# GpSimd's last two residual adds wait for VectorE's gate values

## The chip, the cores and the metric

The kernel runs on one core of one Trainium2 chip. The metric is the device time of one execution in microseconds (us). Five engines run side by side and meet only through semaphores: TensorE (PE, matmuls), VectorE (DVE), ScalarE (ACT), GpSimd (POOL) and SyncE (SP, here a queue of DMA issues). Each engine works through its own instructions in the order of the program.

## What is computed

32 sequences of 128 tokens with 128 features go through an attention-like pooling and then through a layer of eight experts. Cut to what matters:

```python
attn_in = tanh(einsum('bsd,da->bsa', hidden, W1) + b1)
scores = einsum('bsa,a->bs', attn_in, v)
p = softmax(where(mask, scores[:, None, :], -1e30))       # mask: by the type of the sequence
xf = (einsum('bjl,bld->bjd', p, hidden) / cnt).reshape(-1, 128)   # 4096 pooled rows
gate = (tanh(xf @ gate_w.T) + 1.0) * 0.5                  # 4096 x 8
vals, idx = top_k(gate.T, 512)                            # each expert takes its 512 best tokens
y = layernorm(xf[idx], ln_gamma, ln_beta)
o = gelu(y @ fc1.T + b1s) @ fc2.T + b2s                   # per expert
out = x + xf;  out[idx] += o * vals                       # residual, then scatter-add
```

## The kernel before

The kernel is written by hand for five engines; every order in it is the order of the code, and every wait is a semaphore.

**Pooling.** The 32 batches go in eight groups of four (`NG`, `G`). For each group PE makes the exponents' arguments and, after ACT's exponential, the pooled sums in PSUM; DVE divides them (lines 470 to 479) and writes the pooled rows `pg` to SBUF, which raises `pooled_ready`. ACT squares `pg` for the variances (`square`, lines 343 and 375). GpSimd adds `x` to each group's rows in one TENSOR_TENSOR of 128x512 elements (line 282, the residual `res`), which raises `res_ready`; after every second one SP stores a quarter of `res` to the output (line 260).

**Gates and search.** When the last group's gate logits are there, PE transposes them (line 738), ACT takes tanh of both layouts (lines 360 and 361), and DVE computes the gate values `ws` from the transposed one (line 483), a TENSOR_SCALAR of 128x256 that reads `tgT` in SBUF and writes `ws` in SBUF. It raises `ws_ready`. Then twelve rounds narrow each expert's threshold (`raise_threshold`, `compare`). In a round DVE compares `ws` with two candidates (line 491, SCALAR_TENSOR_TENSOR: one input is `ws`, the other a column of `state` repeated, both in SBUF), ACT takes the sign for a third (line 370), PE sums the counts over partitions (lines 747 to 750), DVE copies nine numbers of the next round's table (line 499) and picks (lines 504 and 507). ACT puts one or two squares into each round.

**Table and experts.** GpSimd, after its eight adds, computes the other layout of the gates from `tg` (line 286, twice), and for each half of the batches the reciprocal standard deviation (lines 292 and 294, the second a power), for which it waits for ACT's squares (`sq_ready`). SP then writes `pg` with these columns to a table in DRAM (line 263). GpSimd gathers the experts' rows out of that table by DMA (line 302) and scatter-adds the experts' outputs (line 314); both are issued by GpSimd itself, one instruction for 128 rows.

The lines that the change and the prediction touch: 282, 286, 292, 294 and 302 on GpSimd, 483, 491, 499 and 504 on DVE, 370 on ACT, 750 on PE, 260 and 263 on SP.

Of the kernel before, what the change touches and what calls it, by code (L numbers as in the profile page):

```python
# [26 lines left out]
NG = B // G  # L27
# [36 lines left out]
def build(nc, x, xT, params, codes, consts, itok, fc1T, fc2T, b2s, out):  # L64
    table = nc.dram_tensor("gather_table", [TOK, XW], F32, kind="Internal").ap()

    with ExitStack() as ctx:
# [3 lines left out]
        def sem(name):  # L71
            return ctx.enter_context(nc.semaphore(name))
# [134 lines left out]
        ws_ready = sem("ws_ready")  # L207
# [62 lines left out]
        @blk.gpsimd  # L270
        def _(pool):
            pool.iota(iota_b[:].rearrange("p q t -> p (q t)"), [[1, BW], [0, B]], base=0, channel_multiplier=0,
                      allow_small_or_imprecise_dtypes=True).then_inc(iota_ready, 1)
            pool.iota(iota_a[:].rearrange("p j t -> p (j t)"), [[1, AW], [0, B]], base=0, channel_multiplier=0,
                      allow_small_or_imprecise_dtypes=True).then_inc(iota_ready, 1)
            pool.iota(token[:], [[P, B]], base=-TOK // 2, channel_multiplier=1,
                      allow_small_or_imprecise_dtypes=True).then_inc(iota_ready, 1)
            pool.memset(half[:], -0.5).then_inc(pl, 1)
            for g in range(NG):
                bs = slice(g * G, (g + 1) * G)  # L280
                pool.wait_ge(pooled_ready, g + 1)
                pool.tensor_tensor(res[:, bs, :], xa[:, bs, X0:X0 + D], pg[:, bs, X0:X0 + D], ALU.add).then_inc(res_ready, 1)  # L282

            pool.wait_ge(tanh_ready, 1)
            for h in range(2):
                ins = pool.tensor_scalar(pg[:, h::2, GATE0:GATE0 + E], tg[:, h, :, :], 1.0, 0.5, ALU.add, ALU.mult)
            ins.then_inc(pl, 1)

            for hf in range(2):
                hs = slice(hf * (B // 2), (hf + 1) * (B // 2))  # L290
                pool.wait_ge(sq_ready, (hf + 1) * (B // 2))
                pool.tensor_scalar(var[:, hs], var[:, hs], 1.0 / D, EPS, ALU.mult, ALU.add).then_inc(pl, 1)  # L292
                pool.wait_ge(pl, hf + 3)
                pool.tensor_tensor(pg[:, hs, ONE], var[:, hs], half[:, hs], ALU.pow).then_inc(rstd_ready, 1)
            pool.wait_ge(table_out, 16 * NC)

            def gather(e):
                pool.wait_ge(idx_ready, e + 1)
                if e >= 3:
                    pool.wait_ge(gathered[e % 2], ((e - 1) // 2) * (16 * KT))  # L300
                for j in range(KT):
                    pool.indirect_dma_start(zg[:, e, j, :], None, table,  # L302
                                            bass.IndirectOffsetOnAxis(ap=idx[:, e, j:j + 1], axis=0)
                                            ).then_inc(gathered[e % 2] if e else gathered_0[j // 2], 16)

            def scatter(e):
                if e == 0:
                    pool.wait_ge(res_out, 16 * NC)
                else:
                    pool.wait_ge(scattered, e * (16 * KT))  # L310
                for j in range(KT):
                    if j % (KT // 2) == 0:
                        pool.wait_ge(o_ready, 2 * e + 1 + j // (KT // 2))
                    pool.indirect_dma_start(out, bass.IndirectOffsetOnAxis(ap=idx[:, e, j:j + 1], axis=0),  # L314
                                            o[:, e, j, :], None, compute_op=ALU.add).then_inc(scattered, 16)

            ahead = 4
            for e in range(ahead):
                gather(e)
            for e in range(E):  # L320
                scatter(e)
                if e + ahead < E:
                    gather(e + ahead)
# [613 lines left out]
```

## Time and profile before

| | us |
|---|---|
| median of 3 runs (183.22 to 185.11) | 184.94 |
| the profiled execution, whole | 183.88 |
| its span, first to last instruction | 182.1 |
| PE busy | 129.4 |
| GpSimd busy | 100.6 |
| DVE busy | 85.4 |
| ACT busy | 51.8 |

No engine is busy throughout, so the shares of busy time do not tell the limit; the chain of waits does. Times below are us from the start of the span. L282 is line 282 of the kernel. A row of a timeline gives the start, the busy time, engine, line, operation, the tile written and the tiles read with their shapes, how many instructions it merges (x2), and in brackets how long the engine sat idle before and what ended that.

### The profile page before, as it was taken

The page shows a single profiled execution, that of the slowest core. Times are in us where ns is not written, and L with a number is a line of the kernel's source. Part 1 is how long each engine was busy: PE and PEld are TensorE (multiplying, and loading weights), DVE is VectorE, ACT ScalarE, POOL GpSimd, SP SyncE. Part 2 cuts the span into 40 slices and gives each one's busy share as a digit, 9 for nine tenths or more (in the row PEclk, how much of TensorE's full clock was granted, in tenths as well). Part 3 has the DMA queues.
Part 4 walks back from the last instruction along what each step waited for, and adds up shares of the span by engine and source line. Part 5 has one row for each costly group of instructions (what it writes and reads, how often), then busy time and mean ns, then how long its engine had stood idle before and what let it go on. Part 6 is the DMA issues. An engine that isn't in the chain of part 4 may idle for free.

```text
span 182.1 us, 2734 instructions
## 1 busy us (share of the span) xinstructions
PE 129.4 (71%) x845; PEld 88.0 (48%) x845; DVE 85.4 (47%) x327; ACT 51.8 (28%) x137; POOL 100.6 (55%) x86
## 2 busy tenths in 40 slices
PE   7996999222258879999999999999199299700000
PEld 2242677111123547689849958658048247700000
DVE  1677366877777884381694264170240433300000
ACT  3022577388880000050071050533023061100000
POOL 4000257633024057776087787787787766666660
PEclk9999999965556965588799789999969999965555
DMA  3999974524702802224034254345335241424240
GB/s 102 382 309 312 444 260 130 151 81 116 132 4 87 161 17 66 57 51 122 1 41 74 62 69 67 104 39 109 44 30 117 32 41 20 39 18 37 20 35 8
DMA packets 21340, 18.19 MB, mean 100 GB/s; under 512 B 1745, under 2 KB 18513, under 8 KB 21201
## 3 DMA queue, kind: packets, MB, share of 16 engines
q1 hardware_dynamic: 15360, 13.57, 24.9%
q0 software_dynamic: 5632, 4.36, 18.9%
q10 hardware_dynamic: 336, 0.12, 0.2%
q8 instruction: 6, 0.10, 0.2%
q14 instruction: 6, 0.04, 0.1%
HBM read 11.59 MB, written 6.46 MB: 99 GB/s over the span
## 4 chain that ended last, share of the span: by engine, by line
PE 33%; POOL 31%; issue 18%; DVE 8%; ACT 2%; DMA 2%; ACTq 1%; POOLq 1%; DVEq 0%
POOL out L314 23%; POOL zg L302 7%; PE pair L780 6%; PE quad L653 3%; PE bank L653 3%; PE quad L803 3%; PE quad L661 2%; PE pair L725 2%; DMA out<-xTs,idx 2%; PE bank L816 2%; ACT junk L370 2%; PE quad L725 2%; PE bank L711 1%; PE bank L713 1%; PE pair L750 1%
## 5 line engine op out<-in xcount | busy, mean ns | idle before, releaser
L314 POOL DMA_INDIRECT out<-xTs,idx x32 | 50.9, 1589 | 19.9 <-issue 8.5
L384 ACT ACTIVATE hT<-quad,pf 128x512 f32<-128x512 f32 x32 | 21.7, 688 | 79.2 <-PE quad L803 79.2
L302 POOL DMA_INDIRECT zg<-gather_table,idx x32 | 31.2, 976 | 17.7 <-issue 9.4
L803 PE MATMUL quad<-yT,w1t 128*128 128x512 f32 (+1 forms) x72 | 33.4, 605 | 0.6 <-DVE yT L585 0.4
L816 PEld LDWEIGHTS bank<-w2t,hT 128*128 128x128 f32 x256 | 31.8, 202 | 3.4 <-issue 3.4
L816 PE MATMUL bank<-w2t,hT 128*128 128x128 f32 (+1 forms) x256 | 32.4, 286 | 0.0
L282 POOL TENSOR_TENSOR res<-xa,pg 128x512 f32<-128x512 f32 x8 | 9.4, 1183 | 22.8 <-DVE pg L479 22.8
L803 PEld LDWEIGHTS quad<-yT,w1t 128*128 128x128 f32 x72 | 14.5, 217 | 13.7 <-issue 12.0
L577 DVE TENSOR_SCALAR zn<-zg 128x128 f32<-128x128 f32 (+1 forms) x32 | 9.9, 378 | 21.1 <-DMA zg<-gather_table,idx 21.0
L780 PEld LDWEIGHTS pair<-hot_id,hot_b 128*32 128x32 f16 (+1 forms) x224 | 14.7, 157 | 4.8 <-DVE hot_id L556 2.7
L780 PE MATMUL pair<-hot_id,hot_b 128*32 128x16 f16 (+1 forms) x224 | 15.3, 218 | 1.7 <-DVE hot_id L556 1.7
L594 DVE TENSOR_TENSOR osum<-bank,b2t 128x256 f32<-128x256 f32 x16 | 6.8, 423 | 14.7 <-PE bank L816 14.6
L747 PE MATMUL pair<-cb 128*128 128x1 bf16 x12 | 2.2, 185 | 14.5 <-ACT junk L370 14.5
L491 DVE SCALAR_TENSOR_TENSOR junk<-ws,pf 128x256 bf16<-128x256 f32 x26 | 11.6, 485 | 0.7 <-issue 0.3
L653 PE MATMUL quad<-warm 128*128 128x512 bf16 x30 | 11.9, 534 | 0.0
L792 PE MATMUL pair<-pf,zn 128*128 128x128 f32 x32 | 6.5, 332 | 7.5 <-DVE zn L577 7.5
L585 DVE TENSOR_SCALAR yT<-pair,pf 128x512 f32<-128x512 f32 (+1 forms) x9 | 6.7, 749 | 9.4 <-PE pair L792 9.2
L792 PEld LDWEIGHTS pair<-pf,zn 128*128 128x128 f32 x32 | 4.9, 173 | 8.9 <-DVE zn L577 7.9
L747 PEld LDWEIGHTS pair<-cb 128*128 128x128 bf16 x12 | 1.2, 103 | 15.5 <-ACT junk L370 15.5
L292 POOL TENSOR_SCALAR var<-var 128x16 f32<-128x16 f32 x2 | 0.4, 206 | 14.7 <-ACT sq L375 14.7
L564 DVE TENSOR_SCALAR idx<-pair 32x4 uint32<-32x4 f32 x32 | 5.1, 158 | 6.6 <-PE pair L780 6.1
L597 DVE TENSOR_TENSOR xTs<-osum,zg 128x256 f32<-128x256 f32 (+1 forms) x16 | 6.8, 425 | 2.4 <-DVE osum L594 2.1
(135 smaller groups left out, 166.0 us busy)
## 6 DMA issues: line engine op xcount, KB each, us to landing
gather_table<-pg SPq DMA_DIRECT2D x4, 552.0 KB, 6.2
xTs<-in_xT SPq DMA_DIRECT2D x8, 256.0 KB, 5.3
xa<-in_x SPq DMA_DIRECT2D x4, 512.0 KB, 7.9
w1t<-in_fc1T SPq DMA_DIRECT2D x8, 256.0 KB, 3.0
w2t<-in_fc2T SPq DMA_DIRECT2D x1, 2048.0 KB, 10.9
out<-res SPq DMA_DIRECT2D x4, 512.0 KB, 3.3
b2t<-in_b2s SPq DMA_DIRECT2D x1, 512.0 KB, 11.4
zg<-gather_table,idx POOLq DMA_INDIRECT x32, 2.6
```

The costliest lines, as they stand in the source:

```text
L282: pool.tensor_tensor(res[:, bs, :], xa[:, bs, X0:X0 + D], pg[:, bs, X0:X0 + D], ALU.add).then_inc(res_ready, 1)
L302: pool.indirect_dma_start(zg[:, e, j, :], None, table, bass.IndirectOffsetOnAxis(ap=idx[:, e, j:j + 1], axis=0)).then_inc(gathered[e % 2] ...
L314: pool.indirect_dma_start(out, bass.IndirectOffsetOnAxis(ap=idx[:, e, j:j + 1], axis=0), o[:, e, j, :], None, compute_op=ALU.add).then_inc ...
L384: act.activation(hT[:, u, c, :], ps_f[c], ACT.Gelu_apprx_tanh, bias=pf[:, bass.ds(e * FC + (B1S_ + c), 1)]).then_inc(gelu_ready, 1)
L491: dve.scalar_tensor_tensor(junk[:, c, :], ws[:], state[:, u, 0:1], state[:, u, 4 + c:5 + c].to_broadcast([P, 2 * P]), ALU.subtract, ALU.is ...
L577: ins = dve.tensor_scalar(zn[:, u, None, j, :], zg[:, bass.ds(e, 1), j, X0:X0 + D], zg[:, bass.ds(e, 1), j, MEAN:MEAN + 1], zg[:, bass.ds( ...
L653: pe.matmul(into, warm[:, 0:P], warm[:], start=True, stop=True)
L725: mm = pe.matmul(ps_pool[g % 2][:, k, 0:XW], pT[:, g % 2, k * S:(k + 1) * S], xa[:, g * G + k, 0:XW], start=True, stop=True)
L780: mm = pe.matmul(ps_idx[r:r + n * BW, 0:n * AW], hot_b[:, u:u + n, :, t].rearrange("p e b -> p (e b)"), hot_id[:, u:u + n, :, t].rearrange ...
L792: mm = pe.transpose(ps_z[:, j * P:(j + 1) * P], zn[:, u, j, :], ident)
L803: mm = pe.matmul(ps_f[c][:, cs], w1t[:, u, c * P:(c + 1) * P], yT[:, u, cs], start=True, stop=True)
L816: mm = pe.matmul(ps_o[h][:, j * D:(j + 1) * D], hT[:, u, c, t * P:(t + 1) * P], w2t[:, bass.ds(e, 1), c, :].rearrange("p o d -> p (o d)"), ...
```

## The change

GpSimd waits for `ws_ready` before its seventh residual add (g = 6); the eighth stands behind it in the same queue. Nothing else is changed.

```diff
             for g in range(NG):
                 bs = slice(g * G, (g + 1) * G)
                 pool.wait_ge(pooled_ready, g + 1)
+                if g == NG - 2:
+                    pool.wait_ge(ws_ready, 1)
                 pool.tensor_tensor(res[:, bs, :], xa[:, bs, X0:X0 + D], pg[:, bs, X0:X0 + D], ALU.add).then_inc(res_ready, 1)
```

On GpSimd, from the residual adds to the first power, the program before has these rows (line, operation, tiles, elements, and the semaphores that it waits for):

```order
L282 TENSOR_TENSOR res<-xa,pg 128x512 [waits pooled_ready] x8
L286 TENSOR_SCALAR pg<-tg 128x16x8 [waits tanh_ready]
L286 TENSOR_SCALAR pg<-tg 128x16x8
L292 TENSOR_SCALAR var<-var 128x16 [waits sq_ready]
L294 TENSOR_TENSOR pg<-var,half 128x16 [waits pl]
```

At the same place the changed program has these; two lines are new above them, so that line 282 is now 284, and so on:

```order
L284 TENSOR_TENSOR res<-xa,pg 128x512 [waits pooled_ready] x6
L284 TENSOR_TENSOR res<-xa,pg 128x512 [waits ws_ready,pooled_ready]
L284 TENSOR_TENSOR res<-xa,pg 128x512 [waits pooled_ready]
L288 TENSOR_SCALAR pg<-tg 128x16x8 [waits tanh_ready]
L288 TENSOR_SCALAR pg<-tg 128x16x8
L294 TENSOR_SCALAR var<-var 128x16 [waits sq_ready]
L296 TENSOR_TENSOR pg<-var,half 128x16 [waits pl]
```

No instruction has changed its place; the seventh add has a second wait. On DVE, at the gate values and the first round of the search, both programs have the same rows; these are of before:

```order
L479 TENSOR_TENSOR pg<-quad,rden 128x552
L483 TENSOR_SCALAR ws<-tgT 128x256 [waits tanhT_ready]
L511 UNCONDITIONAL_BRANCH [waits ws_ready]
L491 SCALAR_TENSOR_TENSOR junk,part<-ws,pf 128x256 x2
L498 ISA
L499 ISA [waits third_ready]
L499 COPY pf<-pf 128x9
```

Here `pf` is the buffer that holds `state` and the rounds' table. What DVE does behind `ws` is released by the same semaphore that now releases GpSimd.

## Rows read from the trace of the kernel before

**Rows 1.** The page: span, and the chain that ended last, shares by engine

```profile
span 182.1 us, 2734 instructions
PE 33%; POOL 31%; issue 18%; DVE 8%; ACT 2%; DMA 2%; ACTq 1%; POOLq 1%; DVEq 0%
```

**Rows 2.** Chain in order of time, 33 to 37 us: start, us, what

```profile
33.52 0.39 ACT tgT L360
33.93 1.11 DVE ws L483
...
36.49 0.08 PE pair L750
36.68 0.17 DVE pick L504 x2
```

**Rows 3.** Timeline of GpSimd, 32.3 to 36.7 us

```profile
32.56 2.33 POOL L282 TENSOR_TENSOR res<-xa,pg 128x512 f32<-128x512 f32 x2 [0.63 <-DVE pg L479]
34.97 0.58 POOL L286 TENSOR_SCALAR pg<-tg 128x128 f32<-128x128 f32 x2
```

**Rows 4.** Timeline of DVE, 32.3 to 36.7 us

```profile
31.76 0.72 DVE L479 TENSOR_TENSOR pg<-pair,rden 128x552 f32<-128x552 f32 x1
...
33.93 1.10 DVE L483 TENSOR_SCALAR ws<-tgT 128x256 f32<-128x256 f32 x1 [0.31 <-ACT tgT L360]
35.25 0.55 DVE L491 SCALAR_TENSOR_TENSOR junk<-ws,pf 128x256 bf16<-128x256 f32 x1 [0.22 <-DVE ws L483]
...
35.74 0.47 DVE L491 SCALAR_TENSOR_TENSOR junk<-ws,pf 128x256 bf16<-128x256 f32 x1
...
36.15 0.16 DVE L499 COPY pf<-pf 128x9 f32 x1
```

**Rows 5.** Single lines: ns min/median/max, first and last start, shapes

```profile
L421 DVE TENSOR_SCALAR vsel<-cd,pf x1: 346/346/346, 6.9 to 6.9; 128x256 f32<-128x256 bf16 x1
L407 DVE MEMSET ones<- x1: 272/272/272, 1.2 to 1.2; 128x256 f32 x1
L518 DVE TENSOR_SCALAR_CACHE_REDUCE above<-ws,pf x1: 480/480/480, 55.2 to 55.2; 128x256 f16<-128x256 f32 x1
```

**Rows 6.** The same view of the compares and of GpSimd's lines

```profile
L491 DVE SCALAR_TENSOR_TENSOR junk<-ws,pf x26: 475/483/553, 35.3 to 54.0; 128x256 bf16<-128x256 f32 x26
L286 POOL TENSOR_SCALAR pg<-tg x2: 304/308/311, 35.0 to 35.2; 128x128 f32<-128x128 f32 x2
L282 POOL TENSOR_TENSOR res<-xa,pg x8: 1178/1183/1186, 21.7 to 33.7; 128x512 f32<-128x512 f32 x8
```

**Rows 7.** Timeline of DVE, 39.4 to 43 us, under GpSimd's first power

```profile
39.81 0.48 DVE L491 SCALAR_TENSOR_TENSOR junk<-ws,pf 128x256 bf16<-128x256 f32 x1
...
40.22 0.48 DVE L491 SCALAR_TENSOR_TENSOR junk<-ws,pf 128x256 bf16<-128x256 f32 x1
...
40.63 0.17 DVE L499 COPY pf<-pf 128x9 f32 x1
```

**Rows 8.** Timeline of GpSimd, whole span, from its first power on

```profile
39.50 0.20 POOL L292 TENSOR_SCALAR var<-var 128x16 f32<-128x16 f32 x1 [3.95 <-ACT sq L375]
39.78 2.95 POOL L294 TENSOR_TENSOR pg<-var,half 128x16 f32<-128x16 f32 x1
53.45 0.21 POOL L292 TENSOR_SCALAR var<-var 128x16 f32<-128x16 f32 x1 [10.72 <-ACT sq L375]
53.74 3.09 POOL L294 TENSOR_TENSOR pg<-var,half 128x16 f32<-128x16 f32 x1
65.09 1.35 POOL L302 DMA_INDIRECT zg<-gather_table,idx  x1 [8.26 <-DMA gather_table<-pg]
...
90.67 1.67 POOL L314 DMA_INDIRECT out<-xTs,idx  x1 [5.30 <-DVE xTs L597]
```

**Rows 9.** Timeline of SP's queue, 0 to 70 us

```profile
24.73 10.55 SPq L260 DMA_DIRECT2D out<-res  x4
42.76 15.08 SPq L263 DMA_DIRECT2D gather_table<-pg  x4
```

## The prediction

> **What bounds the kernel now.** I read the page first. No engine bounds the whole span: the chain that ended last lies on PE for 33%, on GpSimd for 31%, and 18% of it are gaps of issue [rows 1]. So the place of the change decides. The chain in order of time shows it: tanh of the logits on ACT, then `ws` on DVE for 1.11 us, then the first round of the search up to its pick at 36.68 [rows 2]. `ws` is on the path, and every later step hangs on it: each round waits for the pick before it, ACT's squares sit in those rounds, the second power on GpSimd waits 10.72 us for the last square, the first gather 8.26 us for the table that needs this power, the first scatter 5.30 us for the first expert's output [rows 8]. I found no wait behind the first pick that something outside this chain ends, so I count a shift of the first pick in full at the end.
>
> The timelines of DVE and GpSimd tell why `ws` is slow. It starts at 33.93 and takes 1.10 us [rows 4]. The nearest rows with 256 elements take 0.27 us (a fill), 0.35 us (a TENSOR_SCALAR, SBUF to SBUF) and 0.48 us (one that also accumulates) [rows 5]. GpSimd's last two adds run from 32.56 to 34.89 [rows 3], so the eighth covers `ws` from its start, and `ws` ends at 35.03, 0.14 us after it. I read this as DVE held off SBUF until GpSimd was done.
>
> The Trainium skill (SBUF — State Buffer, Who interferes with whom) has a rule for it: a VectorE instruction in a 2-port mode and a GpSimd instruction exclude each other for the whole instruction. The 0.14 us between the two ends agree.
>
> **The change, part by part.** *Gain.* The adds of groups 6 and 7 leave the time of `ws`. The sixth add is over by then: the first seven start (32.56 - 21.7) / 6 = 1.8 us apart and take 1.18 us each [rows 3, 6]. I price `ws` without GpSimd at 0.35 us, from the row that it is nearest to in operation and memory, between 0.27 and 0.48 us [rows 5]. It then ends at 34.28 in place of 35.03: 0.75 us earlier (0.62 to 0.83).
>
> *Who is released with it.* GpSimd started its seventh add 0.08 us after the end of the rows that released it (31.76 + 0.72 = 32.48, start 32.56) [rows 3, 4]. With the new wait it starts at 34.28 + 0.08 = 34.36 and ends 1.18 us later, at 35.54 [rows 6]. DVE took 0.22 us from `ws` to the first compare [rows 4], so that it issues this at 34.50: behind GpSimd.
>
> *What the adds now cover.* In place of `ws` they cover the two compares of the first round, 0.48 us each when nothing is in the way [rows 6]. Whether a compare is held by an add the trace does not show directly, for no compare ran beside one. Two places come near.
> Against: two compares and the nine-number copy beside the 2.95 us of the power kept their 0.48, 0.48 and 0.17 us [rows 7, 8]. But that instruction reads 16 elements per partition from each input, and may be done with reading long before its end.
> For: of 26 compares only one took 0.553 us, where the median is 0.483 [rows 6], and it is the first, beside the second gate instruction on GpSimd (line 286), which ends at 34.97 + 0.58 = 35.55 [rows 3]. The compare ends at 35.80 [rows 4], 0.25 us after it, much as `ws` ended 0.14 us after the add.
> An add reads 512 elements of two tiles all along its 1.18 us, which is nearer to the gate instruction than to the power. I take it that a compare is held until an add ends, and then takes 0.25 us more. The bounds are no hold (no loss) and a hold behind both adds and both gate instructions.
>
> By the same section of the Trainium skill a VectorE instruction with two SBUF inputs contends with a GpSimd instruction that reads SBUF; a compare has two. By this rule the compares are held; for a hold through the whole instruction the power is a counterexample here, as its row has no delay.
>
> *The price.* Compare 1 ends at 36.21 before (35.74 + 0.47) [rows 4]. If DVE gets in between the adds, compare 0 ends at 35.54 + 0.25 = 35.79, as before; the eighth add then runs 35.79 to 36.97, and compare 1 ends at 37.22, 1.01 us late. If the adds run back to back as they did (2.33 us for both [rows 3]), they end at 34.36 + 2.33 = 36.69, compare 0 at 36.94, and compare 1 at 36.94 + 0.41 (the spacing of accumulating operations, 36.15 less 35.74 [rows 4]) = 37.35, 1.14 us late. If the gate instructions, which follow 0.08 us after the adds and take 0.58 us, get ahead of compare 1 too, they end at 37.35 and it ends at 37.60: 1.39 us. I take 1.1 us, between the first two. PE's count and DVE's pick wait for compare 1 [rows 2], so all of it is on the path; the 0.75 us gained on `ws` are inside this sum, since the adds start by them.
>
> *What else moves at no cost.* The eighth `res` is ready at 36.7 to 37.0 in place of 34.89. SP's last store of `res` waits for it; behind that on SP stands the table's first store, which began at 42.76 [rows 9]: over 5 us of cover. On GpSimd the two gate instructions stand behind the adds and end by 37.7; the next one there started at 39.50, released by a square [rows 8], 1.8 us later. ACT's first sign needs `ws` alone and is early, but PE needs the compares with it.
>
> **Sum.** 183.88 (the profiled execution: span 182.1 and 1.78 around it) + 1.1 = 185.0 us. The median of the runs shown is 184.94, 1.06 above that execution; a median that lies so high again would give 186.0.
>
> **Rivals.**
> *Compares are free beside the adds* (the reading of the power's rows, the other side). Only `ws` was held: its 0.75 us reach the end, 183.88 - 0.75 = 183.1. This decides if a compare of the first round takes 0.48 us with GpSimd's add beside it. The single 0.553 us speaks against. Chance 0.20.
> *The copy takes the place of `ws`.* Compares free, but the nine-number copy is held like `ws`. Compare 1 would end near 35.46, the copy would be held to 36.69, and the pick would start near 36.85 in place of 36.68: 184.0. The copy was not held under the power [rows 7]. Chance 0.09.
> *`ws` was not held by the add*, and is 1.10 us for another reason; the wait then only delays GpSimd. The adds start at 35.11 and the compares are held behind them: by the first order compare 0 ends at 36.54, the eighth add at 37.72, compare 1 at 37.97, 1.76 us late: 185.6. The 0.14 us between the ends speak against it. Chance 0.06.
> What is left, a clock or DMA effect downstream that the chain does not show, has 0.03.
>
> **How the numbers follow.** Compares held: 0.62, 185.0 us, on its own 184.3 to 186.4. A measurement of this kernel can tell about 1% (1.8 us) from no change; the runs of before alone spread by 1.9 us. All cases lie within 1.76 us of 183.88, so most of the chance is on no change: faster by over 1% 0.04 (the free compares, with a low run), within 1% 0.86, slower by over 1% 0.10 (the upper orders of the held compares and the third rival). The range goes from the free compares, less a little for the runs' spread, to 1.39 us on the highest run shown: 183.0 to 186.5.
>
> **What would show it.** `ws` at 0.35 us, with the seventh add starting behind it: the gain. Compare 0 or 1 at over 0.9 us and ending 0.25 us behind an add: the hold; at 0.48 us: the first rival. The first pick at 37.7 to 38.0 in place of 36.68, and the second power, the first gather and the first scatter later by as much: the shift in full. If these come late by less than the pick, something outside the chain gave time back. I would be wrong if the compares are not held, or if arbitration between the engines holds more than the first round.

## The result, and the profile after

The change made the kernel slightly slower: 185.41 us against 184.07 (medians of 20 runs each), ratio 1.0072 with a 95% interval of 1.0042 to 1.0102, or 0.8 to 1.9 us. That is within 1%. The prediction's sum was 185.0 us, 1.1 us above the profiled execution of before. The median of before over 20 runs, 184.07, lies close to that execution (183.88), unlike the 184.94 of the three runs first shown.

The profile's page of the changed kernel, in the lines of [rows 1]:

```profile
span 183.8 us, 2735 instructions
PE 34%; POOL 28%; issue 16%; DVE 10%; DMA 4%; ACT 2%; DVEq 1%; POOLq 1%; ACTq 1%
```

The two spans cannot simply be subtracted. In this execution the gate values start at 35.16 where they started at 33.93 [rows 4], and no instruction ahead of them was changed. The pooling in front of them ran at a lower granted clock of TensorE. By the view of stretches (stretch, length, busy time and count of PE, PEld, DVE, ACT and POOL, then the granted clock, DMA share and GB/s), first before, then after:

```profile
17.00:33.90 16.90, 15.31 (x116) 11.21 (x116) 9.55 (x33) 9.74 (x34) 8.44 (x8) 1.00 0.73 268
```

```profile
17.00:35.10 18.10, 16.88 (x116) 12.31 (x116) 9.27 (x32) 9.72 (x34) 7.11 (x6) 0.91 0.67 249
```

So from here on all steps are measured from the start of the gate values. GpSimd in the changed kernel, in the timeline, beside [rows 3]:

```profile
31.98 1.18 POOL L284 TENSOR_TENSOR res<-xa,pg 128x512 f32<-128x512 f32 x1 [0.62 <-DVE pg L481]
35.60 2.50 POOL L284 TENSOR_TENSOR res<-xa,pg 128x512 f32<-128x512 f32 x2 [2.45 <-DVE ws L485]
38.19 0.64 POOL L288 TENSOR_SCALAR pg<-tg 128x128 f32<-128x128 f32 x2
```

And DVE, beside [rows 4]:

```profile
35.16 0.29 DVE L485 TENSOR_SCALAR ws<-tgT 128x256 f32<-128x256 f32 x1 [0.31 <-ACT tgT L362]
35.67 1.40 DVE L493 SCALAR_TENSOR_TENSOR junk<-ws,pf 128x256 bf16<-128x256 f32 x1 [0.22 <-DVE ws L485]
...
37.00 1.39 DVE L493 SCALAR_TENSOR_TENSOR junk<-ws,pf 128x256 bf16<-128x256 f32 x1
...
38.32 0.27 DVE L501 COPY pf<-pf 128x9 f32 x1
38.76 0.16 DVE L506 SCALAR_TENSOR_TENSOR pick<-pair,pf 128x4 f32<-128x4 f32 x1 [0.17 <-PE pair L752]
```

The gate values fall from 1.10 to 0.29 us: that is the gain. The compares rise to 1.40 and 1.39 us, from 0.55 and 0.47: that is the price. Each ends shortly after an add does (the second at 38.39, the adds at 35.60 + 2.50 = 38.10). The adds themselves, in the view of one line:

```profile
L284 POOL TENSOR_TENSOR res<-xa,pg x8: 1179/1185/1360, 22.2 to 36.7; 128x512 f32<-128x512 f32 x8
```

The last one begins at 36.7 and takes 1.36 us where all took 1.18 to 1.19 before [rows 6]. I read this as a wait of its own, while the first compare got in between the two adds.

This table takes the starts of four instructions in each kernel's own timeline. The steps are the start of the gate values, the first pick, the last pick of the search, the first scatter and the end of the span.

| us | gate values to first pick | first to last pick | last pick to first scatter | gate values to first scatter | first scatter to end |
|---|---|---|---|---|---|
| before | 2.75 | 18.34 | 35.65 | 56.74 | 91.43 |
| the change | 3.60 | 18.35 | 35.65 | 57.60 | 91.04 |

The 0.85 us lost at the first pick are still there, as 0.86 us, at the first scatter. GpSimd's rows on the way there, beside [rows 8]:

```profile
55.84 3.08 POOL L296 TENSOR_TENSOR pg<-var,half 128x16 f32<-128x16 f32 x1
66.63 1.23 POOL L304 DMA_INDIRECT zg<-gather_table,idx  x1 [7.71 <-DMA gather_table<-pg]
...
92.76 1.67 POOL L316 DMA_INDIRECT out<-xTs,idx  x1 [5.91 <-DVE xTs L599]
```

### The profile page after: what moved, and what is told of

Its sections match the earlier page's. It is cut to its first block, busy times and chain, and to the rows that moved or that the text cites. A ratio compares the mean times of both kernels' runs of the same rounds, so it can differ in the third digit from the quotient of the medians.

```text
span 183.8 us, 2735 instructions
## 1 busy us (share of the span) xinstructions
PE 133.4 (73%) x845; PEld 90.1 (49%) x845; DVE 86.6 (47%) x327; ACT 51.8 (28%) x137; POOL 100.7 (55%) x86
## 4 chain that ended last, share of the span: by engine, by line
PE 34%; POOL 28%; issue 16%; DVE 10%; DMA 4%; ACT 2%; DVEq 1%; POOLq 1%; ACTq 1%
POOL out L316 21%; POOL zg L304 6%; PE pair L782 6%; PE quad L655 3%; PE bank L655 3%; DMA zg<-gather_table,idx 3%; PE quad L805 3%; PE pair L727 3%; PE quad L663 2%; DMA out<-xTs,idx 2%; PE quad L727 2%; PE bank L818 2%; PE bank L713 2%; PE bank L715 2%; ACT junk L372 1%
## 5 line engine op out<-in xcount | busy, mean ns | idle before, releaser
L805 PE MATMUL quad<-yT,w1t 128*128 128x512 f32 (+1 forms) x72 | 35.6, 641 | 0.2 <-DVE yT L587 0.2
L805 PEld LDWEIGHTS quad<-yT,w1t 128*128 128x128 f32 x72 | 15.4, 230 | 14.9 <-issue 12.0
L493 DVE SCALAR_TENSOR_TENSOR junk<-ws,pf 128x256 bf16<-128x256 f32 x26 | 13.4, 553 | 0.7 <-issue 0.3
L794 PE MATMUL pair<-pf,zn 128*128 128x128 f32 x32 | 7.0, 350 | 7.0 <-DVE zn L579 7.0
```

Source lines behind the costliest of these rows:

```text
L493: dve.scalar_tensor_tensor(junk[:, c, :], ws[:], state[:, u, 0:1], state[:, u, 4 + c:5 + c].to_broadcast([P, 2 * P]), ALU.subtract, ALU.is ...
L794: mm = pe.transpose(ps_z[:, j * P:(j + 1) * P], zn[:, u, j, :], ident)
L805: mm = pe.matmul(ps_f[c][:, cs], w1t[:, u, c * P:(c + 1) * P], yT[:, u, cs], start=True, stop=True)
```

## Experiments

All ratios are to the kernel before, on the same chip.

### One add behind the gate values, or three

Run e1 moves the wait to the eighth add; run e2 moves it to the sixth.

```diff
-                if g == NG - 2:
+                if g == NG - 1:        # e1; in e2: NG - 3
                     pool.wait_ge(ws_ready, 1)
```

> The wait stands ahead of the eighth add alone; the seventh runs at once, as before the change. Theory (each add that runs beside the compares holds one of them until it ends): the seventh add is over before the gate values start, the eighth holds the first compare (about 1.4 us in place of 0.48), the second runs in 0.48 to 0.8 us beside the short gate instructions. From the start of the gate values to the first pick: 2.7 to 3.0 us, where before has 2.75 and the change 3.60. Rival (the loss comes with the wait itself or with when GpSimd is released, not with the number of adds): 3.6 us as in the change.

> The wait stands ahead of the sixth add, so three adds run behind the gate values. Theory (one hold for each add): the first two hold the two compares of the first round as in the change (1.4 us each), the third holds what DVE does next, the small copy of the first round or the first compare of the second: the second round's pick comes about 0.9 us later after the gate values than in the change, and the time is near 1.012 of before. Rival (only the first compares can be held, for example because the engines start together): the second round's pick as in the change.

DVE's timeline in e1:

```profile
35.63 0.29 DVE L485 TENSOR_SCALAR ws<-tgT 128x256 f32<-128x256 f32 x1 [0.31 <-ACT tgT L362]
36.15 1.39 DVE L493 SCALAR_TENSOR_TENSOR junk<-ws,pf 128x256 bf16<-128x256 f32 x1 [0.22 <-DVE ws L485]
...
37.47 0.49 DVE L493 SCALAR_TENSOR_TENSOR junk<-ws,pf 128x256 bf16<-128x256 f32 x1
```

And in e2:

```profile
35.75 1.39 DVE L493 SCALAR_TENSOR_TENSOR junk<-ws,pf 128x256 bf16<-128x256 f32 x1 [0.22 <-DVE ws L485]
...
37.08 1.40 DVE L493 SCALAR_TENSOR_TENSOR junk<-ws,pf 128x256 bf16<-128x256 f32 x1
...
38.40 1.13 DVE L501 COPY pf<-pf 128x9 f32 x1
...
39.57 0.16 DVE L506 SCALAR_TENSOR_TENSOR pick<-pair,pf 128x4 f32<-128x4 f32 x1
```

One add holds one instruction for its length, three hold three, and in e2 the third is the copy of nine numbers, 1.13 us in place of 0.17. From the gate values to the first pick e1 takes 38.33 - 35.63 = 2.70 us and e2 39.57 - 35.24 = 4.33. The ratios are 0.9972 (0.9935 to 1.0008) and 1.0084 (1.0033 to 1.0134). The loss goes by the number of adds behind the gate values: e1 has the wait too and loses nothing. The second round adds nothing to it in e2: its pick starts at 41.06, 1.49 us after the first, so that it comes 0.75 us later after the gate values than in the change, where 0.9 was expected. For e2 the expected 1.012 lies inside the interval.

### Why a compare is held: its second input, and GpSimd's reads

Run e3 is the change with the compares' second input (the two steps of the round, columns of `state`) in PSUM. Run e4 is the kernel before with the same edit. The diff is cut to its main lines; the first round's steps are copied to PSUM ahead of the gate values. The per-partition scalar of a compare, `state[:, u, 0:1]`, stays in SBUF.

```diff
+        step = bank[0][:, 0:4].rearrange("p (u c) -> p u c", u=2)
...
-                                              state[:, u, 4 + c:5 + c].to_broadcast([P, 2 * P]),
+                                              step[:, u, c:c + 1].to_broadcast([P, 2 * P]),
...
+                    dve.tensor_copy(step[:, 1 - u, :], rounds[:, bass.ds(r, 1), 3:5].rearrange("p o c -> p (o c)")
+                                    ).then_inc(state_ready, 1)
```

> The change, but the compares read their second input, the two steps of the round, from PSUM, where a small extra copy in each round puts them; the gate values stay in SBUF. Theory (a compare is held because both its inputs come from SBUF): compares of 0.48 to 0.6 us beside the adds in place of 1.4, gate values 0.3 us, and 1.9 to 2.2 us from the start of the gate values to the first pick, where before has 2.75 and the change 3.60. The extra copy may cost up to 0.1 us in each of twelve rounds. Rival (any compare that reads SBUF, or any busy GpSimd, is enough): compares of 1.4 us and 3.6 us as in the change.

> The kernel before with the same steps in PSUM and the same extra copies, as a measure of what that edit costs by itself. Theory: the gate values still take 1.1 us beside the eighth add, the first compare 0.48 in place of 0.55 us, and each round is longer by 0 to 0.1 us, so 0 to 1.2 us in all. Rival (the first compare's 0.55 us is a start-up cost of the loop, not a hold by the gate instruction): 0.55 us again.

GpSimd in e3:

```profile
35.63 2.32 POOL L285 TENSOR_TENSOR res<-xa,pg 128x512 f32<-128x512 f32 x2 [2.45 <-DVE ws L488]
```

DVE in e3:

```profile
35.70 0.48 DVE L496 SCALAR_TENSOR_TENSOR junk<-ws,pf,bank 128x256 bf16<-128x256 f32 x1 [0.22 <-DVE ws L488]
...
36.11 0.48 DVE L496 SCALAR_TENSOR_TENSOR junk<-ws,pf,bank 128x256 bf16<-128x256 f32 x1
...
36.51 0.34 DVE L504 COPY pf<-pf 128x9 f32 x1
```

Beside the same adds both compares now take 0.48 us; only the copy, SBUF to SBUF, is a little long. The first pick comes 37.13 - 35.19 = 1.94 us after the gate values, the shortest way of all without moving an add. That the first compare of before was long for the same reason shows in e4, where it has one SBUF input:

```profile
35.49 1.10 DVE L486 TENSOR_SCALAR ws<-tgT 128x256 f32<-128x256 f32 x1 [0.24 <-ACT tgT L361]
36.81 0.48 DVE L494 SCALAR_TENSOR_TENSOR junk<-ws,pf,bank 128x256 bf16<-128x256 f32 x1 [0.22 <-DVE ws L486]
```

The gate values are as slow as before, the first compare is at 0.48 in place of 0.55 us. The extra copies cost nothing that shows: first to last pick took 18.27 us (before 18.34).

In time neither could be told from before: e3 0.9975 (0.993 to 1.0019), e4 0.9966 (0.9928 to 1.0004). Run e11 measured e3's kernel again:

> The change with the compares' steps in PSUM again, for the time alone, since it had the shortest way from the gate values to the first pick without moving an add. Theory: 1.9 to 2.0 us from the start of the gate values to the first pick, and 0.8 us less than before in all, ratio 0.994 to 0.998. Rival (the gain is taken back by TensorE's clock or by the wait of the scatters): 1.000.

It gave the same steps (1.95 us) and 0.9992 (0.995 to 1.0035). A gain of 0.8 us at the first pick, 0.4%, is as large as the half of such an interval; the traces show it, the times do not settle it. Against the change they do tell: both intervals of e3's kernel end below 1.0042, where that of the change begins. With the adds and the wait in place, and only the hold on the compares gone, the loss of time is gone too.

Run e5 asks the same of the other side. GpSimd's two last instructions only write; the last quarter of the residual is left out of its output.

```diff
+                if g < NG - 2:
                     pool.tensor_tensor(res[:, bs, :], xa[:, bs, X0:X0 + D], pg[:, bs, X0:X0 + D], ALU.add).then_inc(res_ready, 1)
+                else:
+                    pool.memset(res[:, B - 2 * G:B, :] if g == NG - 2 else spare[:], 0.0).then_inc(res_ready, 1)
```

> The change with the last two adds replaced by fills of 128x1024 elements, which only write SBUF; the last quarter of the residual is left out of the output. Theory (a compare is held at the port through which GpSimd reads): compares of 0.48 us beside the fills and 1.9 to 2.1 us from the start of the gate values to the first pick. Rival (any busy GpSimd holds a compare): at least the first compare as long as the fill, over 0.9 us.

GpSimd, and then DVE:

```profile
35.78 0.95 POOL L288 MEMSET res<- 128x1024 f32 x1 [2.42 <-DVE ws L489]
36.67 0.95 POOL L288 MEMSET spare<- 128x1024 f32 x1
```

```profile
35.87 0.49 DVE L497 SCALAR_TENSOR_TENSOR junk<-ws,pf 128x256 bf16<-128x256 f32 x1 [0.22 <-DVE ws L489]
...
36.29 0.48 DVE L497 SCALAR_TENSOR_TENSOR junk<-ws,pf 128x256 bf16<-128x256 f32 x1
...
36.69 0.95 DVE L505 COPY pf<-pf 128x9 f32 x1
```

The compares run beside the first fill unhindered, with both inputs in SBUF; the copy is held by the second one and ends with it, and that delays the first pick to 37.68 - 35.36 = 2.32 us, past the expected 2.1. So two kinds of VectorE instruction are held in two ways: a compare by what GpSimd reads, a copy also by an instruction of GpSimd that only writes. Whether reads alone would hold a copy no run shows.

The Trainium skill (SBUF — State Buffer, Who interferes with whom) says this of the compare: with two SBUF inputs it contends with a GpSimd instruction that reads SBUF and not with one that only writes it. Runs e3 and e5 agree, with 0.48 and 0.49 us in place of 1.40.

### Where else the adds could stand

Run e10 cuts the eighth add of before into four of one batch each, with no wait:

```diff
+                n = 1 if g == NG - 1 else G
+                for b in range(g * G, (g + 1) * G, n):
+                    bs = slice(b, b + n)
```

> The kernel before with its eighth add cut into four of 128x128 elements, one for each batch, and no wait. Theory (VectorE gets in between two GpSimd instructions, so that a hold lasts as long as the piece that runs): gate values 0.3 to 0.6 us in place of 1.10, compares of 0.5 to 0.8 us, 2.1 to 2.5 us from the start of the gate values to the first pick in place of 2.75. Rival (GpSimd's pieces follow each other without letting VectorE in): gate values 1.1 us or more, and 2.75 us.

```profile
35.62 0.38 DVE L487 TENSOR_SCALAR ws<-tgT 128x256 f32<-128x256 f32 x1 [0.31 <-ACT tgT L364]
36.22 0.70 DVE L495 SCALAR_TENSOR_TENSOR junk<-ws,pf 128x256 bf16<-128x256 f32 x1 [0.22 <-DVE ws L487]
...
36.85 0.67 DVE L495 SCALAR_TENSOR_TENSOR junk<-ws,pf 128x256 bf16<-128x256 f32 x1
```

DVE is let in between the pieces: the gate values take 0.38 us, the compares 0.70 and 0.67, and the first pick comes after 2.27 us in place of 2.75. The ratio is 1.0027 (0.9989 to 1.0065): no gain in time that can be measured.

Run e6 moves both adds out of the search, behind the gathers of the third expert, and the last store of the residual behind the table's stores. Run e7 also lets the two gate instructions wait for the first two compares, and e8 adds the steps in PSUM of e3. The diff is cut and serves e9 and e12 as well, which come below.

```diff
+            pool.wait_ge(part_ready, 2)      # e7 and e8; e6: pooled_ready
             pool.wait_ge(tanh_ready, 1)
...
                 gather(e)
+                if e == 2:                   # e9: e == 3
+                    residual(NG - 2)         # e12: left at its old place
+                    residual(NG - 1)
```

> The kernel before with the last two adds moved behind the gathers of the third expert, where GpSimd has 5.3 us of idle time in front of the first scatter, and the last store of the residual behind the table's stores. Theory (both holds go away, that of the gate values and that of the compares): gate values 0.3 us, the first compare held only by the short gate instructions (up to 0.8 us), 1.9 to 2.3 us from the start of the gate values to the first pick in place of 2.75, and about 0.7 us less in all (ratio 0.996). Rival (GpSimd's queue is then late with the fourth expert's gathers or the store with the first scatter): the first scatter not earlier after the gate values than before, 56.7 us.

> The same, and GpSimd's two gate instructions wait until the first two compares are done. Theory: compares of 0.48 us each, 1.8 to 2.0 us from the start of the gate values to the first pick, and 0.8 to 1.0 us less than before in all (ratio 0.995). Rival: as for the run without this wait; or the gate instructions hold a compare of the second round instead, by up to 0.3 us.

> The same again, with the compares' steps in PSUM, so that no compare can be held by a read of GpSimd. Theory: nothing is held in the first rounds, 1.8 to 1.95 us from the start of the gate values to the first pick, rounds as long as before (1.46 us), and a ratio of 0.995 as without it. Rival (the extra copy in each round costs time): a longer second round and a later last pick.

All three were slower than before: 1.0104 (1.006 to 1.0148), 1.0099 (1.0062 to 1.0136) and 1.0101 (1.0055 to 1.0147). The front went as expected, 1.94 us to the first pick in each. The first scatter came 57.81, 57.65 and 57.94 us after the gate values, later than the 56.74 of before; the rival had it right, but not for its reason. In e7 DVE and GpSimd show what happened:

```profile
78.50 2.95 DVE L567 TENSOR_TENSOR hot_id<-hot_a,token 128x512 f16<-128x512 f16 x1
```

```profile
78.81 2.35 POOL L286 TENSOR_TENSOR res<-xa,pg 128x512 f32<-128x512 f32 x2
```

`hot_id`, two SBUF inputs, builds the list of the rows that an expert takes. It needs 0.42 us alone and took 2.95, until both adds were over. PE waited for it (1.67 us in its timeline), and the chain to the first scatter runs over PE there: the way from the last pick to the first scatter took 37.37 us in place of 35.65. GpSimd's own queue was not late, for its last gather in front of the scatter ended at 86.03 and it then waited 5.40 us for VectorE's `xTs`. In e8 `hot_id` took 2.95 us as well; in e6 it was `hot_a`, another instruction with two SBUF inputs, with 3.21 us. It was the same kind of hold at another place.

Run e9 moves the adds on, behind the gathers of the fourth expert, where DVE waits for PE.

> As the run with the late adds and the waiting gate instructions, but the two adds stand behind the gathers of the fourth expert, where VectorE waits for TensorE. Theory (the late adds lost time because they held VectorE's building of a list of slots, 2.95 us in place of 0.42): no VectorE instruction over 0.7 us beside the adds, the gain of 0.85 us at the first pick reaches the first scatter unless the late store of the residual holds it, so 55.9 to 56.5 us from the start of the gate values to the first scatter (before: 56.7), ratio 0.995 to 0.998. Rival (any add there costs as much, or the store does): 57.5 us as in those runs.

The ratio is 0.9959 (0.9923 to 0.9996). No DVE instruction is held there: DVE waits for PE from 83.06 to 86.52, all through the adds. What now ends GpSimd's wait for the first scatter is the late store:

```profile
84.14 2.34 POOL L286 TENSOR_TENSOR res<-xa,pg 128x512 f32<-128x512 f32 x2
...
90.23 1.63 POOL L322 DMA_INDIRECT out<-xTs,idx  x1 [3.76 <-DMA out<-res]
```

The first scatter comes 90.23 - 34.08 = 56.15 us after the gate values, 0.6 earlier than before, though the expert's output was ready at 88.12. Run e12 leaves the seventh add at its old place, which is over before the gate values start, and moves only the eighth.

> As the run with the adds behind the gathers of the fourth expert, but the seventh add stays at its old place (it is over before the gate values start) and only the eighth is moved. Theory (there the last store of the residual, 2.1 us behind the expert's first output, held the first scatter): the store is issued about 1.2 us earlier, the first scatter comes 0.7 to 1.3 us earlier, at 54.9 to 55.4 us from the start of the gate values (before: 56.7; with both adds moved: 56.15), ratio 0.990 to 0.996. Rival (the gain is lost behind the first scatter, in the waits of the later ones): the scatter earlier, the time as with both adds moved, ratio 0.996.

```profile
83.96 1.19 POOL L286 TENSOR_TENSOR res<-xa,pg 128x512 f32<-128x512 f32 x1
...
89.36 1.67 POOL L322 DMA_INDIRECT out<-xTs,idx  x1 [4.21 <-DMA out<-res]
```

The first scatter comes after 89.36 - 33.84 = 55.52 us, 1.2 us earlier than before. That is 0.63 us earlier than with both adds moved, where 0.7 to 1.3 was expected. The ratio is 0.9958 (0.9918 to 0.9997), the same as with both adds moved, as the rival said; behind the first scatter e12 takes 91.34 us where e9 takes 90.37. These two are the only versions whose interval lies below 1, by a hair, and each was measured once.

## Why the prediction came out as it did

**Gate values.** Priced at 0.35 us without GpSimd; 0.29 measured, in the change and in every run that kept the adds away. That they had been held by the eighth add is shown: the add moved, 0.8 us went.

**Who is released with it.** GpSimd's add started 0.15 us after the gate values ended (35.45 to 35.60; priced at 0.08), DVE's compare 0.22 us after. GpSimd was first, as the step had it.

**Compares are held.** This was chosen between rows that spoke for and against. e3, where the second input alone was moved, shows that the compare is held at SBUF for its second input; e5 shows that GpSimd's reads do it. The reading of the one 0.553 us row as a hold was confirmed by e4. A held compare ended 0.29 us behind its add, where 0.25 was priced.

**Order at the port.** The first of the three orders came true: DVE got in between the adds. Compare 1 ended 38.39 - 35.16 = 3.23 us after the start of the gate values, before 36.21 - 33.93 = 2.28: 0.95 late, where this order was priced at 1.01. The sum took 1.1, between two orders.

**From the compares to the pick.** The sum took this way as unchanged, since PE's count and the pick wait for compare 1. It grew shorter: the pick starts 0.37 us after compare 1 ends, before 0.47. The chain of before, in pieces that [rows 2] leave out, tells why; behind it stands the chain of the change:

```profile
35.63 0.08 ACT junk L370
...
36.07 0.17 ACT junk L370
...
36.29 0.18 PE pair L747
```

```profile
37.00 1.41 DVE junk L493 x3
...
38.46 0.20 PE pair L752
```

Before, ACT's sign ended at 36.24, 0.03 us behind compare 1, and PE ran the two matmuls of the sign's count before that of the compares: the pick hung on ACT's sign, and compare 1 was not alone on the path. In the change the sign was over at 36.66 and PE had only the compares' count left. So the first pick is 0.85 us late, and the 1.1 of the sum was 0.25 too much at this place. On the timeline of before this is 36.68 + 0.85 = 37.53, ahead of the 37.7 to 38.0 that the prediction named.

**The shift in full.** The first scatter carries it (0.86 us), and the second power does (0.87 us: 55.84 - 35.16 against 53.74 - 33.93). The first gather does not: it starts 66.63 - 35.16 = 31.47 us after the gate values against 65.09 - 33.93 = 31.16, only 0.31 late. The step that expected it as late as the pick was wrong. It waits for the table's stores in both kernels, and these landed sooner behind the power (7.71 us of waiting against 8.26). The scatter is late in full all the same: in both chains the way from the last pick to it runs over VectorE's lists and PE, not over the first gather.

**At no cost.** The gate instructions ended at 38.83, and GpSimd then sat idle for 2.75 us before the next one. The table's first store was issued 9.68 us after the start of the gate values (44.84 - 35.16) against 8.83 before, later by the 0.85 of the pick and no more. The first to last pick took 18.35 us against 18.34.

**The number.** The trace explains less than the medians moved: 0.86 us at the first scatter, of which this execution got 0.39 back behind it (91.04 us against 91.43), against 1.34 us between the medians, 0.8 to 1.9 by the interval. What makes up the rest was not found. So the hold, its length and its order are shown, but that the 1.1 of the sum lies near 1.34 is in part luck, as at the first pick it was 0.25 too high.

Of the rivals, free compares fell by the 1.40 us rows. The held copy needed free compares; here it came behind both adds and took 0.27 us, 0.1 more than before. The third, gate values not held, fell by the 0.29 us that they took.

## What to carry to other kernels

In these runs a GpSimd instruction that read SBUF along its whole length (the adds) held VectorE's instructions with two SBUF inputs and its TENSOR_SCALAR of the gate values, and one that only wrote (a fill) held a copy but no compare; the power, 16 elements per partition, held nothing. A wait that takes such an instruction from beside one VectorE instruction puts it beside the next, so look at what VectorE runs behind the one that is freed. Keep it away by place (beside a stretch where VectorE waits for another engine), by size (short pieces), or, for a two-input instruction, by giving it one input in PSUM. Measure such steps between two instructions of the trace first: a gain of half a per cent here was clear in the trace and at the edge of what the times could show.

## What the runs showed that was not expected

- The hold can outlast one instruction. `hot_id` in e7 took 2.95 us, through two adds back to back, though its row begins 0.31 us ahead of theirs; in e6 the row of `hot_a` begins 0.58 us ahead, more than the 0.42 that it takes alone. The compares of the change were let in after one add. What decides it was not tried.
- The 2.95 us of GpSimd's power hold nothing, neither compares nor copies [rows 7, 8], while a fill of 0.95 us holds the copy of nine numbers for all of it (e5).
- TensorE's granted clock moves the runs by about as much as the change. Beside the 0.91 against 1.00 ahead of the gate values, which two runs without an edit there show too (from 17.00 to 33.70 e12 has 1.00 and its gate values start at 33.84, e10 has 0.90 and they start at 35.62), the stretch from the last pick to the first scatter took 35.65 us in before and after at 0.72, but 34.91 us in e4 at 0.75:

```profile
55.02:90.67 35.65, 33.47 (x287) 24.74 (x286) 21.81 (x73) 2.42 (x4) 17.52 (x17) 0.72 0.31 72
```

```profile
56.51:91.42 34.91, 32.23 (x286) 23.67 (x287) 21.96 (x73) 2.42 (x4) 17.29 (x17) 0.75 0.31 73
```

The first row is before, the second e4; nothing in this stretch was edited. Part of e3's and e10's shorter way to the first scatter (55.33 and 55.72 us, both at 0.74 in this stretch) is likely of this kind. Runs e9 and e12 are at 0.76 and 0.74 there, but in them the first scatter waited for a store.
